# The shared expert moved from the causal layer to the search stage; rounding and input scaling moved to ScalarE

### What is the reference?

```python
q = q * cos + _rotate_half(q) * sin          # causal layer
k = k * cos + _rotate_half(k) * sin
...
h = h + causal_attention(layer_norm(h))
x = layer_norm(h)
scores = sigmoid(x @ gate_weight.T)
topk_score, topk_ids = top_k(scores.T, capacity)
xg = x[topk_ids]
out = einsum(silu(xg @ Wg) * (xg @ Wu), Wd) * topk_score
y = zeros.at[topk_ids].add(out)
shared = silu(x @ Ws_g.T) * (x @ Ws_u.T) @ Ws_d.T
return h + y + shared
```

### What was edited?

- The shared expert's matmuls, SiLU and products leave the causal layer. The transposed normalised rows are stored to DRAM (`xT_d`), and the layer's output rows are stored without the shared part.
- In the search stage the shared expert is computed in 16 groups of 512 tokens. TensorE runs three steps of it ahead of each round's matmul, more between the steps that follow, and the rest before the first expert's transposes. ScalarE evicts, GpSimd multiplies and adds for ten groups and VectorE for six.
- In the causal layer ScalarE rounds the rotated queries and keys to bf16 (`act_round`), as its last work of a turn, and scales the next input inside the probabilities (`act_input_norm`). VectorE computes a shift for the latter.
- The index list reaches GpSimd through SBUF, not through DRAM.
- In the token layers the next layer's weights are loaded earlier.

```diff
                 pe_qk(ph, pe, G, F)
             if K:
                 ph.wait(pe, "ot", K.s, K.it)
-            if B:
-                pe_up(ph, pe, B, G, F, UP_BEGIN)
             if K:
                 pe_project(ph, pe, K)
+            if B and F:
+                ph.wait(pe, "mx", F.s, F.it)
+            if B and not F:
+                ph.wait(pe, "ex", 1 - B.s, B.it, B.s)
+            if B and not K:
+                ph.wait(pe, "sT", 1 - B.s, B.it, B.s)
             if B:
                 pe_logits(ph, pe, B)
-                pe_up(ph, pe, B, G, F, UP_REST)
                 pe_scores_T(ph, pe, B)
-                pe_shared_down(ph, pe, B, V)
...
                 ph.inc(nc.scalar.activation(pT[s][:, h % NPT, :], keys_bank(ph, s, h)[:, 0:SCOLS], ACT.Exp, scale=SCALE), "p", s)
+                if h == NORM_AFTER and F and ph is not tok:
+                    act_input_norm(ph, act, F)
...
                 ph.wait(act, "lg_ps", s, B.it)
                 ph.inc(nc.scalar.activation(sig[s][:], bank[1 - s][3][:, 0:T * E].rearrange("p (t e) -> p t e", e=E),
                                             ACT.Exp, scale=-1.0), "ex", s)
-                ph.wait(act, "tb", s, B.it, 0)
-                table(ph, B, 0, ACT.Silu)
-                for f in range(FSC):
-                    ph.wait(act, "sh_ps", s, B.it, 2 * f + 1)
-                    ph.inc(nc.scalar.activation(flat_pT(s)[:, f * S:(f + 1) * S], up_bank(s, 2 * f), ACT.Silu), "sg", s)
             if K:
                 act_norm(ph, act, K)
             if B:
                 ph.wait(act, "sT_ps", s, B.it)
                 ph.wait(act, "s_st", s, B.it, 0)
                 ph.inc(nc.scalar.copy(sT[s][:], bank[s][3][0:E, 0:S]), "sT", s)
-                table(ph, B, 1, ACT.Exp)
+            if G:
+                act_round(ph, act, G)
...
-            ph.wait(dve, "xp", s, F.it, 0)
-            ch.link(lambda: nc.vector.tensor_copy(top, flat(qk[s])))
+            ph.wait(dve, "rd", s, F.it)
             ch.link(lambda: nc.vector.tensor_tensor(flat(rem[s]), flat(qk[s]), top, ALU.subtract))
...
         def input_norm_end(ph, dve, turn):
-            norm_scale(Chain(ph, dve, turn, "nl"), turn.it, hcur[turn.s], h1[turn.s], "rstd0", "x0")
+            s = turn.s
+            ph.wait(dve, "rstd0", s, turn.it)
+            ph.inc(nc.vector.scalar_tensor_tensor(shift0[s][:], mv[s][:, :, 0], -1.0, rstd[s][:], ALU.mult, ALU.mult), "ns0", s)
+
+        def act_input_norm(ph, act, turn):
+
+            s = turn.s
+            ph.wait(act, "ns0", s, turn.it)
+            for t in range(T):
+                last = nc.scalar.activation(h1[s][:, t, :], hcur[s][:, t, :], ACT.Identity,
+                                            bias=shift0[s][:, t:t + 1], scale=rstd[s][:, t:t + 1])
+            ph.inc(last, "x0", s)
+
+        def act_round(ph, act, G):
+
+            s = G.s
+            ph.wait(act, "sl", s, G.it, ROTARY_LINKS)
+            ph.wait(act, "xp", s, G.it, 0)
+            ph.inc(nc.scalar.copy(stack[s][:].rearrange("p t s h (m d) -> p (t s h) m d", d=DH)[:, :, 0, :],
+                                  qk[s][:].rearrange("p t s h d -> p (t s h) d")), "rd", s)
 
...
                 ph.wait(dve, "wo_ps", s, K.it)
                 ph.wait(dve, "r_in", s, K.it)
+                ph.wait(dve, "y_st", s, K.it, 0)
                 bc.inc(nc.vector.tensor_tensor(flat_tok(hout[s]), bank[s][1][:, 0:2 * D], flat_tok(resid[s]), ALU.add))
...
-            if B:
-                for f in range(FSC):
-                    ph.wait(dve, "sg", b, B.it, f + 1)
-                    ph.wait(dve, "sh_ps", b, B.it, 2 * f + 2)
-                    ph.inc(nc.vector.tensor_tensor(flat_pT(b)[:, (FSC + f) * S:(FSC + f + 1) * S],
-                                                   flat_pT(b)[:, f * S:(f + 1) * S], up_bank(b, 2 * f + 1), ALU.mult),
-                           "sh", b)
             if G:
                 dve_split(ph, dve, sc, G)
-            if B:
-                ph.wait(dve, "dn_ps", b, B.it)
-                ph.wait(dve, "y_st", b, B.it, 0)
-                ph.inc(nc.vector.tensor_tensor(flat_tok(att[b]), bank[1 - b][0][:, 0:2 * D], flat_tok(hout[b]), ALU.add), "y", b)
 
 
...
-                        tok.wait_apart(sp, "qk", 1, it + 1, None, c_in, 48)
+                        tok.wait_apart(sp, "qk_ps", 1, it + 1, None, c_in, 48)
                         load_qk(l + 1)
 
                     def next_v():
-                        tok.wait_apart(sp, "v", 1, it + 1, None, c_in, 48)
+                        tok.wait_apart(sp, "v_ps", 1, it + 1, None, c_in, 48)
                         load_v(l + 1)
 
                     def next_back():
                         tok.wait_apart(sp, "hb2", 1, it + 1, None, c_in, 48)
                         load_back(l + 1)
+
+                    def next_ffn():
+                        tok.wait_apart(sp, "w1_ps", 1, it + 1, None, c_in, 48)
+                        load_ffn_part(l + 1, w1, "w1")
+                        tok.wait_apart(sp, "w2_ps", 1, it + 1, None, c_in, 48)
+                        load_ffn_part(l + 1, w2, "w2")
...
+                        ph.wait_apart(sp, "h1T", s, B.it, None, c_in, 48)
+                        ph.inc(sp.dma_start(xT_d[:, :, rows], nT[s][:]), "n_st", s)
...
-                        ph.wait(sp, "y", s, B.it)
-                        ph.inc(sp.dma_start(y_out[rows, :].rearrange("(t p) d -> p t d", p=P), att[s][:]), "y_st", s)
+                    if K:
+                        s = K.s
+                        rows = bass.ds(K.it * (NST * S) + s * S, S)
+                        ph.wait(sp, "var1", s, K.it)
+                        ph.inc(sp.dma_start(y_out[rows, :].rearrange("(t p) d -> p t d", p=P), hout[s][:]), "y_st", s)
...
+        def shared_products(eng, vec_eng, q):
+
+            for f in range(FSC):
+                v = q * FSC + f
+                eng.wait_ge(ssilu, v + 1)
+                eng.wait_ge(scopy, v + 1)
+                if q >= 2 and f == 0:
+                    eng.wait_ge(sdown_ps, SROWS * (q - 1))
+                vec_eng.tensor_tensor(shh[q % 2][:, f, :], shs[v % 2][:], shu[v % 2][:], ALU.mult).then_inc(sprod, 1)
+
+        def shared_sum(eng, vec_eng, q):
+            eng.wait_ge(sycp, 2 * q + 2)
+            eng.wait_ge(sr_in[q % 2], 16 * (q // 2) + 16)
+            vec_eng.tensor_tensor(shr_res[q % 2][:], shy[q % 2][:], shr_res[q % 2][:], ALU.add).then_inc(sadd, 1)
 
...
+                nc.gpsimd.tensor_tensor(idx[u][:], ids_i[u][:], none[:], ALU.add).then_inc(idx_ok[u], 1)
...
+            for q in range(POOL_GROUPS + 1):
+                if q < POOL_GROUPS:
+                    shared_products(pool, nc.gpsimd, q)
+                if q:
+                    shared_sum(pool, nc.gpsimd, q - 1)
...
+            for q in range(SG + 1):
+                for f in range(FSC if q < SG else 0):
+                    v = q * FSC + f
+                    act.wait_ge(sgate_ps, v + 1)
+                    if v >= 2:
+                        act.wait_ge(sprod, v - 1)
+                    nc.scalar.activation(shs[v % 2][:], ps_g[v % 2][:], ACT.Silu).then_inc(ssilu, 1)
+                    act.wait_ge(sup_ps, v + 1)
+                    nc.scalar.copy(shu[v % 2][:], ps_u[v % 2][:]).then_inc(scopy, 1)
+                for j in range(2 if q else 0):
+                    act.wait_ge(sdown_ps, SROWS * (q - 1) + 2 * j + 2)
+                    if q >= 3:
+                        act.wait_ge(sadd, q - 2)
+                    nc.scalar.copy(shy[(q - 1) % 2][:, 2 * j:2 * j + 2, :], ps_y[j][:, 0:2 * D].rearrange("p (g d) -> p g d", g=2)
+                                   ).then_inc(sycp, 1)
...
+            dve.wait_ge(sprod, FSC * POOL_GROUPS)
+            for q in range(POOL_GROUPS, SG + 1):
+                if q < SG:
+                    shared_products(dve, nc.vector, q)
+                if q == POOL_GROUPS:
+                    dve.wait_ge(sadd, POOL_GROUPS)
+                else:
+                    shared_sum(dve, nc.vector, q - 1)
...
+            def shared_steps():
+
+                for q in range(SG + 1):
+                    for f in range(FSC if q < SG else 0):
+                        v = q * FSC + f
+                        g, u, x = ps_g[v % 2], ps_u[v % 2], shx[q % 2]
+                        gate, up = slice(f * P, (f + 1) * P), slice(FS + f * P, FS + (f + 1) * P)
+                        top, low = slice(0, D64), slice(D64, P)
+                        if f == 0:
+                            pe.wait_ge(sx_in[q % 2], 16 * (q // 2) + 16)
+                        if v >= 2:
+                            pe.wait_ge(ssilu, v - 1)
+                        nc.tensor.matmul(g[:], ws1[:, 0, gate], x[:, 0, :], start=True, stop=False)
+                        yield
+                        if v >= 2:
+                            pe.wait_ge(scopy, v - 1)
+                        nc.tensor.matmul(u[:], ws1[:, 1, up], x[:, 1, :], start=True, stop=False)
+                        yield
```

(128 more changed lines are left out.)

77 lines of the change are left out of this document (39 added, 38 removed).

### What does the profiler show before the change?

One profiled execution on the slowest core, in us unless ns is written; L12 is line 12 of the kernel. 1 busy time (PEld: TensorE's weight loads), 2 busy tenths in 40 slices (PEclk: granted clock), 3 DMA queues, 4 the chain that ended last, 5 costly groups with the idle time before them and its releaser, 6 DMA issues. The chain is left out here.

```text
span 4998.5 us, 115949 instructions
## 1 busy us (share of the span) xinstructions
PE 4692.5 (94%) x39756; PEld 3623.3 (72%) x39756; DVE 3694.6 (74%) x8998; ACT 2656.7 (53%) x5788; POOL 1162.9 (23%) x1094
## 2 busy tenths in 40 slices
PE   5999999999999999999999999789999946999998
PEld 4777777788887788887778888567777733666665
DVE  7888887788887788887778888589999854343432
ACT  2666666666666666666666666445555511111111
POOL 3333321121121112111122221100000002454543
PEclk8999999999999999999999999899999967999999
DMA  6555555545545544455544445345444411333332
GB/s 136 114 114 114 113 109 106 111 99 104 105 101 103 114 99 98 101 106 106 113 100 101 98 98 106 76 95 111 105 106 105 103 53 34 82 73 90 71 92 46
DMA packets 1258912, 488.49 MB, mean 98 GB/s; under 512 B 1062350, under 2 KB 1245446, under 8 KB 1258790
## 3 DMA queue, kind: packets, MB, share of 16 engines
q1 hardware_dynamic: 1231046, 450.02, 41.3%
q0 software_dynamic: 27744, 36.92, 4.5%
HBM read 162.41 MB, written 60.28 MB: 45 GB/s over the span
## 5 line engine op out<-in xcount | busy, mean ns | idle before, releaser
L689 ACT ACTIVATE pT<-banks 128x384 f32<-128x384 f32 x1920 | 861.2, 499 | 303.3 <-PE banks L472 296.4
L918 DVE TENSOR_REDUCE mx<-banks 128x4 f32<-128x768 f32 x768 | 719.3, 950 | 199.7 <-PE banks L439 199.7
L1176 POOL TENSOR_TENSOR rstd<-ve,half 128x2 f32<-128x2 f32 x288 | 215.9, 750 | 2480.6 <-DVE ve L824 2480.6
L392 PE MATMUL banks<-maskb,eyeb 128*128 128x384 bf16 (+1 forms) x2048 | 639.8, 312 | 50.9 <-DVE mx L922 19.7
L439 PE MATMUL banks<-qkT 128*128 128x192 bf16 (+2 forms) x3840 | 636.2, 249 | 0.0
L472 PE MATMUL banks<-qkT 128*128 128x192 bf16 (+2 forms) x3840 | 618.9, 247 | 0.6 <-ACT banks L692 0.5
L556 PE MATMUL banks<-w,pT 128*128 128x192 f32 x3072 | 554.6, 331 | 0.0
L556 PEld LDWEIGHTS banks<-w,pT 128*128 128x128 f32 x3072 | 492.9, 190 | 42.4 <-issue 21.9
L542 PE MATMUL banks<-nT,w 128*128 128x256 f32 x1920 | 476.7, 385 | 17.3 <-DMA b<-in_b 7.7
L750 ACT ACTIVATE pT<-banks,b 128x256 f32<-128x256 f32 x768 | 293.8, 481 | 328.9 <-PE banks L545 328.9
L370 PE MATMUL banks<-wqk,hTa 97*128 97x384 f32 (+1 forms) x1280 | 450.4, 494 | 8.4 <-DMA wqk<-in_wqkv 7.0
(11 more groups left out here) (243 smaller groups left out, 9105.9 us busy)
## 6 DMA issues: line engine op xcount, KB each, us to landing
hcur<-hbuf SPq DMA_DIRECT2D x160, 192.0 KB, 2.5
resid<-hbuf SPq DMA_DIRECT2D x160, 192.0 KB, 2.5
amb<-am_d SPq DMA_DIRECT2D x130, 192.0 KB, 3.0
hbuf<-hout SPq DMA_DIRECT2D x128, 192.0 KB, 2.0
exp_wg<-in_ewg SPq DMA_DIRECT2D x16, 768.0 KB
exp_wu<-in_ewu SPq DMA_DIRECT2D x16, 768.0 KB
exp_wd<-in_ewd SPq DMA_DIRECT2D x16, 576.0 KB
xs<-xr SPq DMA_DIRECT2D x32, 272.0 KB, 2.2
```

Of the source, the lines that this page charges most:

```text
L392: nc.tensor.matmul(part(dst), eyeb[:], part(mask), start=True, stop=ph is not tok)
L689: ph.inc(nc.scalar.activation(pT[s][:, h % NPT, :], keys_bank(ph, s, h)[:, 0:SCOLS], ACT.Exp, scale=SCALE), "p", s)
L918: last = nc.vector.tensor_reduce(mx[s][:, :, at].rearrange("p t h -> p h t"), src[:, :, 0:SCOLS].rearrange("p h (t k) -> p h t k", t=T), A ...
```

### How fast was the old version?

| what | value |
|---|---|
| median of three runs | 4996.29 us (4989.03 to 4998.8) |
| the profiled execution, its span | 5000.32 us, 4998.5 us |
| PE, DVE, ACT, POOL busy over the span | 4692.5, 3694.6, 2656.7, 1162.9 us |
| causal layer, 3700 to 3800 us: PE, DVE, ACT busy | 96.73, 91.11, 58.42 us |
| last matmuls of the causal layer, first experts' matmuls | about 4037 us, about 4180 us |
| 4100 to 4200 us: PE, DVE busy, granted clock | 37.67, 59.20 us, 0.59 |
| 4300 to 5000 us: PE busy, granted clock | 677.98 us, 0.99 |
| PE idle before its matmuls on `wqk` and on `in_b` loads, all layers | 8.4 us, of it 7.0 on DMA, and 17.3 us, of it 7.7 on DMA |

### What did the forecast say?

VectorE was to limit the causal layer and TensorE the search stage: 4996 us plus 87 (search), less 26 (causal turns), 8 (drain) and 12 (weight loads) gave 5037 us, forecast as 5040 us, range 4985 to 5085 us.

### Did it help?

Slower: a run takes 3.4% more time than it did.

The changed kernel took 5164.52 us (median of 4 runs, 5159.76 to 5168.7) where the kernel before took 4997.55 us in the same session: a ratio of 1.0336 (95% interval 1.0323 to 1.0349), 167 us slower. The profiled execution has a span of 5166.9 us, 168.4 us more than before.

The account below looks back on a forecast made before the run.

Parts of the forecast that it names:

- forecast sum: Whole kernel: 4996 + 87 - 26 - 8 - 12 = 5037 us, given as a forecast of 5040 us.
- the drain: End of the causal layer: some 8 us gained, beside the 26 us over its 32 turns.
- the causal turn would fall by 0.8 us: Causal layer: VectorE loses about 3 us a turn, most not reaching the end; 0.8 us a turn, 26 us over 32.
- Giving the input scaling to ScalarE: Causal turn: VectorE loses the input scaling, 0.5 us set against the 1.2 us worse after the shift.
- VectorE's wait of 1 us for the first row scores: Causal turn: about 1 us in which VectorE waited for the first row scores, counted among the gains.
- TensorE's clock was taken as unchanged: Causal layer: the prediction names no clock change there; half clock is mentioned only for the search before the change.
- The wait for ScalarE's rounding: Causal turn: VectorE waits for ScalarE's rounding, about 2.9 us after the shift where 1.7 us before, 1.2 us worse.
- the search stage would become TensorE's: Between causal layer and experts: TensorE sets the stage, about 230 us in place of 143, 87 us longer.
- 6.4 us a turn: Causal layer: shared expert's TensorE time, 55.9 / 8.75; times 32 gives 205 us to place in the search stage.
- the earlier weight loads in the token layers: Token layers: loading weights earlier should give back about 12 us.

### Why was the prediction wrong?

The main cause of the 167 us is that the work went to a place with too little room: the search stage grew by 107.7 us (154.1 to 261.8 us), and with the shared expert left out of it the kernel took 5056.5 us in place of 5164.5. The second cause is that the layer which the work had left did not get faster but slower, by 2.0 us in each of its turns (23.17 to 25.19 us), 62.5 us in all.

The forecast sum was 5037 us, 127 us under the measured time. About 88 us of the miss are the causal turns, 24 the search stage, 10 the token layers and 4 the drain at the end of the causal layer.

**That the causal turn would fall by 0.8 us, was the step that failed.** It rose by 2.0 us. VectorE had been busy for 91 of 100 us there, so taking work off TensorE could bring little by itself, which was seen; but three parts of the step were wrong:

- *Giving the input scaling to ScalarE was counted as 0.5 us gained.* ScalarE runs in order, and the scaling was put before its last exponential: it waited 1.8 us for the shift and scaled for 0.98 us, and the value products, and VectorE behind them twice for 0.9 us, waited for it. With the scaling alone back on VectorE the kernel took 5128.1 us, 36 us less, and a turn 23.98 us. The forecast looked only at which work VectorE loses, not at what the other engine's queue holds up.
- *VectorE's wait of 1 us for the first row scores was counted as gone, since TensorE had less to do.* It grew to 1.3 us, on top of the wait for the rounding. The first scores come after ScalarE's normalisation and four transposes, and none of these were the shared expert's. TensorE's spare time lay ahead of them.
- *TensorE's clock was taken as unchanged.* The idle time that the shared expert left (3.3 and 1.6 us a turn) ends just before these transposes. They and the first scores ran at 1.2 GHz: in one turn the granted clock was 0.50 from 3703.6 to 3709.6 us and 1.00 from 3710.5 us on, and over 100 us of the layer it fell from 1.00 to 0.86. With idle matmuls in these gaps it was 1.00 and the kernel took 5142.2 us, 22 us less; in the trace the turns alone are 31.7 us shorter. The Trainium skill (TensorE: Matmul & The Clock Gate, What's actually happening) says that the clock follows how busy the engine has been of late, between the same two levels; this trace agrees: the same mask matmul takes 0.42 us after the gaps and 0.27 us later in the same turn.

**The wait for ScalarE's rounding was foreseen with its right length, about 2.9 us forecast and 2.8 us measured, but it is not what sets the turn.** With the rounding alone back on VectorE the wait vanished, the wait for the row scores grew from 1.3 to 3.6 us, and the time was 5169.6 us, the same. It counts only once TensorE's way beside it is short: with the idle matmuls in, taking it back gave about 10 us (5132.1 against 5142.2 us).

With rounding and scaling back on VectorE and the idle matmuls in, the turn was 22.50 us, 0.67 us under the kernel before, and the kernel took 5081.8 us. So the move of the shared expert itself is worth about 21 us there over 31 turns, against 205 us of work placed elsewhere. That this lies near the forecast 0.8 us a turn is chance: the forecast was for a kernel with rounding and scaling on ScalarE.

**That the search stage would become TensorE's, was right; its size was too small.** Forecast was a stage of 230 us, 205 us of shared work and 25 us of its own, 87 us more than before. TensorE's part of the stage took 253 us (4092.0 to 4345.2 us): 225 us busy, 15.4 us waiting at the start for the shared expert's first rows, and 13 us in small gaps, 6 of them waits for VectorE's list building. The two kinds of idle time were left out of the sum. From the last matmul of the causal layer to the first expert's SiLU the stage is 111.5 us longer (149.2 to 260.7 us). The shared work itself measured 12.82 us for each of 16 groups, which is 205 us as forecast. That agreement is partly luck. The forecast divided the busy time of these matmuls in 200 us of the kernel before by 8.75 turns and got 6.4 us a turn. Each of their three kinds runs 12 times a turn, so the 96, 96 and 108 in that stretch are 8, 8 and 9 turns; that makes 6.7 us a turn, or 215 us, and it counts overlaps twice.

**The drain was to give 8 us.** From the last sigmoid to the last matmul of the layer were 4.9 us before and are 1.1 us now, a gain of 4 us. It is the difference between the 111.5 us and the 107.7 us of the stage from the last sigmoid on.

**That the earlier weight loads in the token layers would give 12 us, missed as far as is known.** Everything up to the first router scores is 1.8 us shorter. In the seven traces with this change, whose token layers are alike, that piece ends between 3301.5 and 3317.2 us, so 1.8 us is within the scatter. TensorE's 7.7 us of waiting for the loads of `in_b` are gone. It still waits 6.7 us for the query and key weights over all layers, where it was 7.0 us. What keeps these late was not tried.

### What carries over to other kernels?

Before work is moved into an engine's idle time, add up the idle time of that stage: here TensorE was busy for 31 of the 140 us from 4040 to 4180 us, and the remaining 109 us got 205 us of work; what did not fit, and new waits, became the stage's length. Count, too, what the place that loses the work can give back: here 21 us, in the best of the kernels that were run. Relieving a full engine gives only what the next way leaves, and an operation handed to another engine costs whatever stands behind it in that engine's queue; it would have to go where its input is already there, which no run here tried. A wait in the profile is worth its length only if nothing else ends just after it: take it away alone and see whether it comes back under another name.

### What did the runs show of the hardware?

- Idle matmuls made a kernel faster by 22 us (5164.5 to 5142.2 us; its 31 turns by 31.7 us), by filling gaps of 3.3 and 1.6 us, with a granted clock of 1.00 in place of 0.86.
- Some of VectorE's smallest operations became as long as GpSimd's large ones. Timeline of the changed kernel in the search:

```profile
4134.19 1.80 POOL L1864 TENSOR_TENSOR shr_r<-shr_y,shr_r 128x768 f32<-128x768 f32 x1 [2.62 <-ACT shr_y L1936]
4134.21 0.08 DVE L1959 DVE_READ_ACCUMULATOR sel_junk<-sel_sc,sel_cand 128x1 f32 x1
4134.21 1.80 DVE L1966 TENSOR_TENSOR sel_above<-sel_cand,sel_bits 128x1 int32<-128x1 int32 x1
```

  The median of that 128x1 operation (`sel_above`) is 0.155 us, its longest 1.796 us, and before the change no one of them took over 0.157 us; the 29 of them took 11.5 us where 29 medians are 4.5 us. The one shown began 0.02 us after GpSimd's operation and ended 0.02 us after it. The Trainium skill (SBUF — State Buffer, SBUF: two separate sides) says that the two engines share a pair of ports which one of them holds for its whole instruction; this trace agrees. What this costs in the kernel's time was not told apart.
